# Quantised FFN: rounding the sigmoid and two thirds of up on POOL in float, with POOL's library loaded in the experts

**Profile.** One profiled execution on the slowest core, in us unless ns is written; L12 is line 12 of the kernel. 1 busy time (PEld: TensorE's weight loads), 2 busy tenths in 40 slices (PEclk: granted clock), 3 DMA queues, 4 the chain that ended last, 5 costly groups with the idle time before them and its releaser, 6 DMA issues.

```text
span 500.4 us, 9468 instructions
## 1 busy us (share of the span) xinstructions
PE 360.4 (72%) x3001; PEld 236.1 (47%) x3001; DVE 378.9 (76%) x1216; ACT 261.1 (52%) x526; POOL 159.3 (32%) x351
## 2 busy tenths in 40 slices
PE   0238999999999548999813889999999815950037
PEld 0112566666665335989701246666665403410037
DVE  7699999999973554574346999999999352789892
ACT  1110477767778126334301067777787712699841
POOL 0832234546553277300073334453432010000000
PEclk9999999999999658999965579999999975985559
DMA  8156343233311012145124113221210000000002
GB/s 220 44 143 236 108 111 96 74 97 108 94 45 60 5 57 61 49 174 191 48 63 107 42 44 79 65 63 52 58 45 2 3 1 0 1 0 0 0 2 84
DMA packets 54175, 34.14 MB, mean 68 GB/s; under 512 B 4950, under 2 KB 51030, under 8 KB 54126
## 3 DMA queue, kind: packets, MB, share of 16 engines
q1 hardware_dynamic: 48862, 29.47, 20.1%
q10 hardware_dynamic: 4240, 1.97, 1.6%
q0 software_dynamic: 1024, 2.10, 1.4%
HBM read 16.26 MB, written 10.49 MB: 53 GB/s over the span
## 4 chain that ended last, share of the span: by engine, by line
PE 47%; DVE 20%; issue 13%; ACT 6%; DMA 5%; POOL 5%; SPq 2%; ACTq 1%; POOLq 0%; DVEq 0%
PE ps L755 10%; PE ps L722 8%; PE ps L742 7%; DVE mx L642 6%; PE ps L995 3%; DMA qstack<-mt 3%; PE ps L1207 3%; PE ps L986 3%; PE ps L1201 3%; DVE am L1116 2%; PE ps L792 2%; DVE kstack L1132 1%; PE ps L780 1%; PE ps L818 1%; PE ps L771 1%
## 5 line engine op out<-in xcount | busy, mean ns | idle before, releaser
L642 DVE TENSOR_REDUCE mx<-ps 128x2 f32<-128x512 f32 x256 | 172.8, 686 | 9.4 <-PE ps L742 9.0
L513 ACT ACTIVATE ex<-ps 128x512 f32<-128x512 f32 x256 | 137.8, 603 | 24.5 <-PE ps L722 23.1
L742 PE MATMUL ps<-kstack,qstack 122*128 122x256 bf16 x512 | 95.3, 302 | 13.1 <-DVE mx L642 8.5
L722 PE MATMUL ps<-qstack,kstack 128*128 128x256 bf16 x512 | 80.9, 279 | 4.7 <-ACT ex L513 3.2
L755 PE MATMUL ps<-ex,vpad 128*32 128x256 f32 x1024 | 68.5, 385 | 0.1
L742 PEld LDWEIGHTS ps<-kstack,qstack 122*128 122x128 bf16 x512 | 45.8, 102 | 45.3 <-DVE mx L642 32.8
L722 PEld LDWEIGHTS ps<-qstack,kstack 128*128 128x128 bf16 x512 | 46.5, 100 | 23.7 <-ACT ex L513 11.6
L1207 PE MATMUL ps<-w3t,kstack 128*128 128x128 f32 x96 | 13.2, 309 | 39.0 <-ACT kstack L1088 39.0
L755 PEld LDWEIGHTS ps<-ex,vpad 128*32 128x32 f32 x1024 | 26.7, 109 | 24.8 <-issue 11.1
L490 POOL TENSOR_SCALAR xn<-x,nw,nmr 128x128 f32<-128x128 f32 x32 | 14.1, 447 | 57.4 <-DVE nmr L604 57.1
L1207 PEld LDWEIGHTS ps<-w3t,kstack 128*128 128x128 f32 x96 | 13.0, 224 | 39.9 <-ACT kstack L1088 39.9
(11 more groups left out here) (189 smaller groups left out, 628.0 us busy)
## 6 DMA issues: line engine op xcount, KB each, us to landing
kstack<-kd SPq DMA_DIRECT2D x32, 192.0 KB, 3.0
qstack<-qparts SPq DMA_DIRECT2D x96, 64.0 KB, 2.6
w<-in_L_ffn_W SPq DMA_DIRECT2D x16, 256.0 KB, 3.1
kd<-c SPq DMA_DIRECT2D x6, 512.0 KB, 2.7
kd<-c SPq DMA_DIRECT2D x6, 384.0 KB, 3.6
ot<-xs_d SPq DMA_DIRECT2D x23, 64.0 KB, 1.8
ys_d<-on SPq DMA_DIRECT2D x23, 64.0 KB, 1.6
ctxt<-in_ctx SPq DMA_DIRECT2D x4, 256.0 KB, 6.3
```

Of the source, the lines that this page charges most:

```text
L513: C.activation(ex[:, n % 4, r, :, :], st_bank[u % 3][:, :].rearrange("p (k q) -> p k q", k=2), ACT.Exp, scale=ISQ).then_inc(sm("exp_done"), 1)
L642: V.reduce_max(mx[:, n % 2, :, r, p], a_bank[u % 3][:, :].rearrange("q (t k) -> q t k", t=2), AX.X).then_inc(sm("red_done"), 1)
L722: last = T.matmul(st_bank[u % 3][:, S * t:S * t + S], kstack[:, b % RING, r, s, P * t:P * t + P], qstack[:, b % RING, s, :], start=(t == 0 ...
L742: last = T.matmul(a_bank[u % 3][:, S * t:S * t + S], qstack[0:MROW, n % RING, p, P * t:P * t + P], kstack[0:MROW, n % RING, r, p, :], star ...
```

**Old kernel.**

| | before |
|---|---|
| time, median of 3 runs | 501.95 us (501.59 to 503.85) |
| span of the profiled execution | 500.4 us |
| time of the profiled execution | not listed apart from the three runs |
| busy: PE, DVE, ACT, POOL | 360.4, 378.9, 261.1, 159.3 us |
| mean granted TensorE clock | 0.877 of full speed |

**Reference program.**

```python
def act_qdq(x):
    qmax = 2.0 ** (ACT_BITS - 1) - 1.0          # ACT_BITS = 16
    scale = jnp.maximum(jnp.max(jnp.abs(x)) / qmax, 1e-12)
    return jnp.clip(jnp.round(x / scale), -qmax - 1.0, qmax) * scale

def fixed_qdq_u16(x):
    scale = 1.0 / 65536.0
    return jnp.clip(jnp.round(x / scale), 0.0, 65535.0) * scale

x = act_qdq(x)
up = act_qdq(x @ lpbq_dequant(w_up).T)
gate = act_qdq(x @ lpbq_dequant(w_gate).T)
sig = fixed_qdq_u16(jax.nn.sigmoid(gate))
gate = act_qdq(gate * sig)
o = act_qdq(gate * up)
return o @ lpbq_dequant(w_down).T
```

**Modification.** At the head of POOL's part of the experts a memset and a partition all-reduce of one column are added, each waited for. In the FFN, POOL adds 192 (1.5 x 2^7) to every sigmoid block in float, which leaves steps of 2^-16, and clips it from above; DVE's product subtracts the offset again in a scalar_tensor_tensor. The sigmoid ring has eight buffers instead of four, and ACT and DVE no longer convert it. Up is scaled and offset by 1.5 x 2^23 in place, blocks 0 to 7 on POOL after the sigmoids and ahead of the fourth all-reduce, blocks 8 to 11 on ACT; DVE's product subtracts that offset.

```diff
@@ -43,6 +43,8 @@
 RING = 4
 ISQ = float(DK) ** -0.5
 MAGIC = 1.5 * 2.0 ** 23
+SIG_STEPS = 1.5 * 2.0 ** 7
+SIG_TOP = SIG_STEPS + 1.0 - 2.0 ** -16
 NB = FC * B * S // 512
 
 
@@ -155,6 +157,7 @@
         wrs = sb("wrs", [P, 3 * FF // BLK])
         sc = sb("sc", [P, 26])
         spare = sb("spare", [P, 1])
+        warm = sb("warm", [P, 2])
         am = sb("am", [P, 5, NB])
         ex_flat = ex[:, :, :, :, :].rearrange("p a b c d -> p (a b c d)")
         neg = ex_flat[0:3 * RING, 0:PAIRS * S // 2].bitcast(BF16)
@@ -862,6 +865,8 @@
                     sp.dma_start(ys_d[k * P:k * P + P, :], ysb[:, k % 2, :]).then_inc(sm("y_stored", k % 2), 16)
 
         def experts_pool(pool):
+            link(pool, G.memset(warm[:, :], 0.0), "pool_chain")
+            link(pool, G.partition_all_reduce(warm[:, 1:2], warm[:, 0:1], P, bass.bass_isa.ReduceOp.max), "pool_chain")
             for c in range(4):
                 col = slice(512 * c, 512 * c + 512)
                 pool.wait_ge(sm("a_k", 1), 2 * c + 2)
@@ -1009,9 +1014,7 @@
 
         xit = c28[:, 0:2048]
         gi = w12[:, 0:3072].bitcast(I16)
-        ui = w12[:, 3072:6144].bitcast(I16)
-        sig = [w12[:, 6144 + 512 * i:6656 + 512 * i] for i in range(4)]
-        sq = [c28[:, 2048 + 256 * i:2304 + 256 * i].bitcast(U16) for i in range(4)]
+        sig = [w12[:, 6144 + 512 * i:6656 + 512 * i] for i in range(4)] + [c28[:, 2048 + 512 * i:2560 + 512 * i] for i in range(4)]
         u_blocks = [kst_f[:, 512 * i:512 * i + 512] for i in range(NB, 16)] + [qst_f[:, 512 * i:512 * i + 512] for i in range(8)]
 
         def gb(i):
@@ -1023,11 +1026,10 @@
         def gib(i):
             return gi[:, 512 * i:512 * i + 512]
 
-        def uib(i):
-            return ui[:, 512 * i:512 * i + 512]
-
         def col(i):
             return sc[:, i:i + 1]
+
+        ACT_U = 8
 
         def ff_sp(sp):
             o_v = out.rearrange("b (t p) d -> p (b t) d", p=P)
@@ -1042,7 +1044,14 @@
                 G.partition_all_reduce(col(k + 8), col(k), P, bass.bass_isa.ReduceOp.max).then_inc(sm("max_all"), 1)
             gmax(0)
             gmax(1)
-            gmax(2)
+            for i in range(NB):
+                if i == 9:
+                    gmax(2)
+                pool.wait_ge(sm("sg_done"), i + 1)
+                G.tensor_scalar(sig[i % 8], sig[i % 8], SIG_STEPS, SIG_TOP, ALU.add, ALU.min).then_inc(sm("sq_done"), 1)
+            pool.wait_ge(sm("scales"), 2)
+            for i in range(ACT_U):
+                G.tensor_scalar(ub(i), ub(i), col(19), MAGIC, ALU.mult, ALU.add).then_inc(sm("um_done"), 1)
             gmax(3)
             gmax(4)
 
@@ -1058,39 +1067,28 @@
             for i in range(NB + 2):
                 evac(i)
             act.wait_ge(sm("scales"), 1)
-            for i in range(NB + 2):
+            for i in range(NB + 1):
                 if i < NB:
                     C.activation(gib(i), gb(i), ACT.Copy, scale=col(17)).then_inc(sm("gi_done"), 1)
-                if 1 <= i <= NB:
+                if i >= 1:
+                    k = i - 1
                     act.wait_ge(sm("gi_done"), i)
-                    if i >= 5:
-                        act.wait_ge(sm("sq_done"), (i - 5) // 2 + 1 if i % 2 else (i - 4) // 2)
-                        act.wait_ge(sm("sq_act"), (i - 4) // 2)
-                    C.activation(sig[(i - 1) % 4], gib(i - 1), ACT.Sigmoid, scale=col(16)).then_inc(sm("sg_done"), 1)
-                if i >= 2 and i % 2:
-                    act.wait_ge(sm("sg_done"), i - 1)
-                    if i >= 6:
-                        act.wait_ge(sm("p_done"), i - 5)
-                    C.activation(sq[(i - 2) % 4], sig[(i - 2) % 4], ACT.Copy, scale=65536.0).then_inc(sm("sq_act"), 1)
+                    if k >= 8:
+                        act.wait_ge(sm("p_done"), k - 7)
+                    C.activation(sig[k % 8], gib(k), ACT.Sigmoid, scale=col(16)).then_inc(sm("sg_done"), 1)
                 if i < 5:
                     evac(NB + 2 + 2 * i)
                     evac(NB + 3 + 2 * i)
-            for i in range(5):
-                up_int(act, i)
+            act.wait_ge(sm("scales"), 2)
+            for i in range(ACT_U, NB):
+                C.activation(ub(i), ub(i), ACT.Copy, scale=col(19), bias=MAGIC).then_inc(sm("um_act"), 1)
             act.wait_ge(sm("scales"), 3)
             act.wait_ge(sm("p_done"), NB)
             for i in range(NB):
                 C.activation(gib(i), gb(i), ACT.Copy, scale=col(21)).then_inc(sm("ai_done"), 1)
-                if 5 + i < NB:
-                    up_int(act, 5 + i)
             for i in range(NB):
                 act.wait_ge(sm("o_magic"), i + 1)
                 C.activation(gb(i), gb(i), ACT.Copy, bias=-MAGIC).then_inc(sm("o_int"), 1)
-
-        def up_int(act, i):
-            if i == 0:
-                act.wait_ge(sm("scales"), 2)
-            C.activation(uib(i), ub(i), ACT.Copy, scale=col(19)).then_inc(sm("ui_done"), 1)
 
         def ff_dve(dve):
             def dl(ins):
@@ -1125,44 +1123,39 @@
             dve.wait_ge(sm("max_all"), 2)
             scale_of(9, 14, 16, 1)
             def product(i):
-                if i % 2:
-                    dve.wait_ge(sm("sq_act"), i // 2 + 1)
-                else:
-                    dve.wait_ge(sm("sq_done"), i // 2 + 1)
-                V.tensor_tensor(gb(i), gib(i), sq[i % 4], ALU.mult).then_inc(sm("p_done"), 1)
-
-            for i in range(NB):
-                for j in (2 * i + 2, 2 * i + 3):
-                    if j < NB:
-                        dve.wait_ge(sm("gu_evac"), NB + j + 1)
-                        last = amax(1, j, ub(j))
-                if i == 5:
-                    dl(last)
-                    V.reduce_max(col(2), am[:, 1, 0:NB], AX.X).then_inc(sm("max_own"), 1)
-                if i == 7:
+                dve.wait_ge(sm("sq_done"), i + 1)
+                V.scalar_tensor_tensor(gb(i), sig[i % 8], SIG_STEPS, gib(i), ALU.subtract, ALU.mult).then_inc(sm("p_done"), 1)
+
+            def p_amax(i):
+                dve.wait_ge(sm("p_done"), i + 1)
+                return amax(2, i, gb(i))
+
+            for i in range(2, NB):
+                dve.wait_ge(sm("gu_evac"), NB + i + 1)
+                last = amax(1, i, ub(i))
+                if i >= 5:
+                    product(i - 5)
+                if i >= 6:
+                    p_amax(i - 6)
+            dl(last)
+            V.reduce_max(col(2), am[:, 1, 0:NB], AX.X).then_inc(sm("max_own"), 1)
+            for i in range(NB - 5, NB):
+                product(i)
+                p_amax(i - 1)
+                if i == NB - 4:
                     dve.wait_ge(sm("max_all"), 3)
                     scale_of(10, 14, 18, 2)
-                if i % 2 == 0:
-                    dve.wait_ge(sm("sg_done"), i + 1)
-                    V.tensor_scalar(sq[i % 4], sig[i % 4], 65536.0, None, ALU.mult).then_inc(sm("sq_done"), 1)
-                if i >= 1:
-                    product(i - 1)
-                if i >= 2:
-                    dve.wait_ge(sm("p_done"), i - 1)
-                    amax(2, i - 2, gb(i - 2))
-            product(NB - 1)
-            for i in range(NB - 2, NB):
-                dve.wait_ge(sm("p_done"), i + 1)
-                last = amax(2, i, gb(i))
-            dl(last)
-            dl(V.tensor_scalar(col(24), col(16), 1.0 / 65536.0, None, ALU.mult))
+            dl(p_amax(NB - 1))
             V.reduce_max(col(3), am[:, 2, 0:NB], AX.X).then_inc(sm("max_own"), 1)
             dve.wait_ge(sm("max_all"), 4)
-            scale_of(11, 24, 20, 3)
+            scale_of(11, 16, 20, 3)
             for i in range(NB):
                 dve.wait_ge(sm("ai_done"), i + 1)
-                dve.wait_ge(sm("ui_done"), i + 1)
-                V.tensor_tensor(ub(i), gib(i), uib(i), ALU.mult).then_inc(sm("au_done"), 1)
+                if i < ACT_U:
+                    dve.wait_ge(sm("um_done"), i + 1)
+                else:
+                    dve.wait_ge(sm("um_act"), i - ACT_U + 1)
+                V.scalar_tensor_tensor(ub(i), ub(i), MAGIC, gib(i), ALU.subtract, ALU.mult).then_inc(sm("au_done"), 1)
                 if i >= 1:
                     dve.wait_ge(sm("au_done"), i)
                     amax(3, i - 1, ub(i - 1))
```

**Forecast.** POOL's price per 128x512 operation was the crux, with DVE's product and maximum binding the stage behind the fourth all-reduce. Terms -5.15 + 5.3 - 0.5 gave about -0.3 us: 501.6 us, no measurable change, range 498.5 to 505.5.

**Effect.** Change in run time: +5.2%.

| | before | after |
|---|---|---|
| time, median | 501.77 us (4 runs, 500.31 to 503.85) | 527.50 us (4 runs, 526.77 to 530.95) |
| ratio to before | | 1.0524 (95% interval 1.048 to 1.0568) |
| profiled execution: its time and span | span 500.4 us | 528.2 us, span 526.5 us |
| busy PE, DVE, ACT, POOL | 360.4, 378.9, 261.1, 159.3 us | 359.0, 380.4, 252.7, 188.2 us |
| second all-reduce starts at | 434.93 us | 434.44 us |

With a fourth run the kernel before stands at 501.77 us instead of 501.95. The changed kernel is 5.2% slower. The last two lines say where: between the second all-reduce (scale of gate) and the fourth (scale of gate times sigmoid) lie 28.81 us before and 55.55 us after, 26.74 us more.

A forecast was written before the change was run, and what follows sets the result against it.

The forecast's parts named there:

- The load ahead of the first all-reduce is done once and can be paid in the experts: Ahead of the FFN's first all-reduce: if a one-time load, the experts' added all-reduce pays it, removing nearly all of 5.15 us.
- one all-reduce among the sigmoid blocks: FFN: at 1.23 us a block POOL keeps ACT's pace, does one all-reduce in between, ends the sigmoids near 459 us.
- the term of +5.3 us for a later fourth all-reduce: FFN: the all-reduce scaling the gated product starts near 469 us instead of 463.74, 5.3 us later.
- Done once: Reading of the 5.15 us issue before the FFN's first all-reduce as a single load, payable in the experts.
- One price for POOL's 128x512 operation, 1.23 us, with 1.5 as the bad case.: POOL's FFN blocks: 1.23 us estimated from 2 and 128 columns, 1.5 from 256 columns with bf16 output.
- ACT ends its sigmoids near 456.4 us: FFN: without rounding the sigmoid, ACT's last one ends near 456.4 us on the old time axis instead of 459.
- The up blocks stand ahead of the fourth all-reduce and delay it: FFN, POOL: eight up blocks after the sigmoids add 9.8 us before the all-reduce that scales the gated product.
- The stage with the product of both saves about 0.5 us of waits: Stage behind the fourth all-reduce, 17.23 us, bound by DVE's product and maximum: loses some 0.5 us of waits.
- The way to slower: POOL at 1.5 us per block: sigmoids end near 461, up blocks near 473, 9.4 us late, 505.6 us in all.

**Why the prediction was wrong.**

The main cause of the slowdown is the order of the work on POOL. Elementwise blocks now stand between the all-reduces, and each time POOL goes from one kind of work to the other it changes its configuration (a MODIFY_POOL_CONFIG pair in its queue, here called a library change) and stands idle for 5.7 to 7.6 us; a slow elementwise form comes beside it. The time from the second all-reduce (scale of gate) to the fourth (scale of gate times sigmoid) grew from 28.81 to 55.55 us, by 26.74 us, where the whole span grew by 26.1. Leaving out the third all-reduce (scale of up, 0.38 us by itself), and with it the changes on both sides of it, took 14.53 us of that away; changing only the form of the sigmoid's operation on POOL, from add and minimum to multiply and add, took 7.54; both together took 17.86 (one run), and moving the eight up blocks from POOL to ACT as well gave 29.27 us, with a time of 503.03 us against 501.94 before.

- *The load ahead of the first all-reduce is done once and can be paid in the experts* (-5.15 us in the sum). This is the step that failed first, and it failed twice over. POOL was idle for 6.20 us ahead of the all-reduce added in the experts, for 7.02 us on the way back to the elementwise work behind it, and for 5.97 us again ahead of the FFN's first all-reduce: nothing was gained, as the 5.15 us that were to go measured 5.26. The same change of kind then struck inside the FFN, where the forecast counted one all-reduce among the sigmoid blocks as nothing: with elementwise blocks on either side it cost 5.92 + 0.38 + 7.29 = 13.6 us. The fourth all-reduce paid a further 6.03 us behind the up blocks, and some 2.4 us of the way back behind the second one were lost too. So the term of +5.3 us for a later fourth all-reduce measured +26.74. The trace before held the hint: a MODIFY_POOL_CONFIG pair and 5.85 us idle where an all-reduce followed elementwise work, no pair where it followed another all-reduce. "Done once" was one reading, "done at each change of kind" the other, and the forecast gave the second neither a price nor a chance. The Trainium skill (GPSIMD Engine Reference, section Instruction dispatch) says that the first call of a freshly loaded POOL kernel pays about 6 us for loading its code; the 5.7 to 6.4 us ahead of the all-reduces that follow elementwise work here agree with it. The ways back, 6.8 to 7.6 us, were longer, and no row shows what fills either.
- *One price for POOL's 128x512 operation, 1.23 us, with 1.5 as the bad case.* There are two prices. Add with minimum took 1.91 us and set the pace of the stage, since ACT delivers a block every 1.22 us; multiply with add took 0.69. The sigmoid blocks with multiply and add instead took 0.61 us at the least and 1.08 at the most. The forecast's line through rows of smaller shapes and other operations gave neither.
- *ACT ends its sigmoids near 456.4 us.* Right: 456.1 us.
- *The up blocks stand ahead of the fourth all-reduce and delay it.* The mechanism was right, and the size was wrong in both directions: the blocks took 5.8 us, not 9.8, but a library change of 6 us comes behind them.
- *The stage with the product of both saves about 0.5 us of waits.* It saved 0.71 us.
- *The way to slower* was forecast as a POOL block of 1.5 us, with the fourth all-reduce 9.4 us late and 505.6 us in all. By the forecast's own terms that is 9.3 us late (473 against 463.74), and the time lies just past the end of its range, 505.5. The direction was right; the library changes were not in it.

**What to carry to other kernels.**

Before elementwise work goes to POOL in a stage that also uses a partition all-reduce, count how often POOL will go from one kind to the other: here each way there took 5.7 to 6.4 us and each way back 6.8 to 7.6, while the all-reduce itself took 0.35 to 0.38 in the changed kernel. The one change ahead of an all-reduce that was hidden here, with no up block on POOL, had nothing of the other kind on POOL between it and its use, and DVE was busy for as long behind POOL's last block; the early all-reduce had elementwise work behind it, and paying there saved nothing. And a price for an operation on POOL is best read from rows of the same pair of operations: two pairs on the same shape took 1.91 and 0.69 us here.

**What the runs showed of the hardware beyond that.**

DVE's product of two operands in SBUF took 0.69 us in the changed kernel while POOL was idle, and 0.77 to 1.10 us beside POOL's sigmoid blocks. In the kernel without the third all-reduce one took far longer (timeline of all engines in that run, lines of POOL and DVE; L1052 and L1125 are the up blocks and the product):

```profile
464.34 2.69 POOL L1052 TENSOR_SCALAR kstack<-kstack,sc 128x512 f32<-128x512 f32 x4
464.38 5.86 DVE L1125 SCALAR_TENSOR_TENSOR kstack<-w 128x512 f32<-128x512 f32 x1 [0.20 <-POOL w L1049]
467.01 2.68 POOL L1052 TENSOR_SCALAR qstack<-qstack,sc 128x512 f32<-128x512 f32 x4
```

It began 0.04 us after POOL's first up block and ended 0.55 us after the eighth. With the sigmoid in the form multiply and add and no third all-reduce it went the other way: DVE's product began 0.07 us ahead of POOL's first up block, DVE's products took 0.68 to 0.69 us, and POOL's first four up blocks took 4.24 us instead of 2.69. The Trainium skill (SBUF — State Buffer, section SBUF: two separate sides) says that a DVE instruction with two SBUF inputs and a POOL instruction that reads SBUF need the same pair of ports, and that whichever starts first holds it for its whole instruction while the other is blocked. In these two runs the order of starts agrees, but the block of 5.86 us lasted over eight POOL instructions and not one. Two other runs do not agree. In the changed kernel a product that also began 0.04 us after POOL's first up block took only 1.18 us:

```profile
478.18 3.11 POOL L1054 TENSOR_SCALAR kstack<-kstack,sc 128x512 f32<-128x512 f32 x4
478.22 1.18 DVE L1127 SCALAR_TENSOR_TENSOR kstack<-w 128x512 f32<-128x512 f32 x1 [0.20 <-POOL w L1051]
```

With only the sigmoid's form changed, a product that began 0.05 us after POOL's first up block took 0.67 us, and POOL's four blocks took 3.73. What decides who waits, and for how long, stays open.
